# Reordering the first ten tiles and the weight loads of a mixture-of-experts kernel, with a third weight place in its tail

## The edit

Four parts. In the first ten tiles the order on TensorE, VectorE, ScalarE and SyncE changes: norms ahead of copies, transposes one tile further ahead, modulation loads 10 and 11 ahead of tiles 8 and 9. On GpSimd tile 8's shift stands ahead of the first gather. In the main loop `weights_b(u + 1)` stands ahead of the two `slots` instead of behind them. In the tail a third place, laid over the buffers of the tile pipeline (`xt`, `xb`, `xm`, `x1` and part of `h1`, now one tensor), takes every third unit; the units come in three streams, and loads are issued up to three or four units ahead.

```diff
-EVEN = NTB
+THIRD = -(-NTL // 3)
...
+    tail = sb("tail", [128, 13 * D])
+    xt = tail[:, 0:4 * D]
+    xb = tail[:, 4 * D:6 * D]
+    xm = tail[:, 6 * D:8 * D]
+    x1 = tail[:, 8 * D:10 * D]
+    h1 = tail[:, 10 * D:13 * D]
...
     def fold(h):
-        return xm[part[h], 0:D]
+        return x1[part[h], D:2 * D]
+    def place_of(l):
+        return l % 2 if l < NU else (1, 0, 2)[(l - NU) % 3]
+    def loads(l):
+        return sum(place_of(n) == place_of(l) for n in range(l + 1))
+    def before_in_place(l):
+        return max((n for n in range(l) if place_of(n) == place_of(l)), default=None)
...
         def unit(q):
             pe.wait_ge(S["a_hc"], 2 * (j + 1))
-            pe.wait_ge(S["d_WA%d" % (l % 2)], 16 * (l // 2 + 1))
+            pe.wait_ge(S["d_WA%d" % place_of(l)], 16 * loads(l))
...
     def tensor_program(eng):
...
+        raw(10)
         flip(0, 0)
-        raw(10)
+        raw(11)
         for i in range(LEAD):
-            if i < 5:
+            if i + 1 < LEAD:
                 flip(i + 1, 0)
-            if i == 0:
-                raw(11)
             logits_a(i)
             if i:
                 logits_b(i - 1)
             if i == 2:
                 spread_mod(10)
-            if i == 5:
+            if i == 6:
                 rank_group(0)
-            if 5 <= i < LEAD - 1:
-                flip(i + 1, 0)
         logits_b(LEAD - 1)
+        spread_mod(11)
         rank_group(1)
-        spread_mod(11)
         before(LEAD)
         before(LEAD + 1)
+        flip(LEAD, 0)
         before(LEAD + 2)
-        flip(LEAD, 0)
         logits_a(LEAD)
+        logits_b(LEAD)
+        rank(LEAD)
         turn(0, LEAD + 1)
-        logits_b(LEAD)
...
     def scalar_program(eng):
...
         norm(3)
-        copies(0)
         root2(4)
         norm(4)
+        copies(0)
+        root2(5)
+        norm(5)
         copies(1)
         raw_copy(10)
         quarters(0)
-        copies(2)
-        root2(5)
-        norm(5)
-        quarters(1)
-        copies(3)
-        raw_copy(11)
         root2(6)
         norm(6)
+        copies(2)
+        quarters(1)
+        raw_copy(11)
+        root2(7)
+        norm(7)
+        copies(3)
...
     def gpsimd_program(eng):
...
         def weights_a(l):
...
-            if l >= 2:
-                po.wait_ge(S["p_mA"], last(l - 2) + 1)
+            if w == 2 and m is None:
+                po.wait_ge(S["v_x1"], NT)
+                po.wait_ge(S["p_tri"], 2 * NT)
+                po.wait_ge(S["a_z"], NT)
+                for r in range(2):
+                    po.wait_ge(S["d_xs%d" % r], 16 * (NT // 2))
+            elif m is not None:
+                po.wait_ge(S["p_mA"], last(m) + 1)
...
         weights_a(0)
+        shift(LEAD)
         gather(0)
-        shift(LEAD)
         gather(1)
...
             if u == 0:
                 weights_b(u + 1)
                 enlist(s - 1)
+            if 1 <= u and s <= NT:
+                weights_b(u + 1)
             slots(b + 4)
             slots(b + 5)
-            if 1 <= u and s <= NT:
-                weights_b(u + 1)
             weights_a(u + 2)
         put(NF - 2)
         for j in range(NF, NB):
             q = 2 * (j - NF)
-            if q + 1 < NTL:
-                weights_b(load(NF + q + 1))
+            if q:
+                if q + 2 < NTL:
+                    weights_b(load(NF + q + 2))
+            else:
+                weights_b(load(NF + 1))
+                weights_a(load(NF + 2))
+                weights_b(load(NF + 2))
             if j + 2 < NB:
                 gather(j + 2)
+            if j + 4 < NB:
+                slots(j + 4)
             if q:
                 put_unit(q - 1)
             else:
                 put(NF - 1)
-            if q + 2 < NTL:
-                weights_a(load(NF + q + 2))
-            if j + 4 < NB:
-                slots(j + 4)
-            if q + 2 < NTL:
-                weights_b(load(NF + q + 2))
-            put_unit(q)
             if q + 3 < NTL:
                 weights_a(load(NF + q + 3))
+                weights_b(load(NF + q + 3))
+            put_unit(q)
+            if q + 4 < NTL:
+                weights_a(load(NF + q + 4))
...
     for j in range(NTL):
-        order[j] = j // 2 + (j % 2) * EVEN
+        order[j] = j // 3 + (j % 3) * THIRD
```

More of the change, by code:

```diff
@@ L184, in build_nc @@
     rowsI = sb("rowsI", [128, NB], I32)
-    ev = sb("ev", [128, 2 + NL])
+    ev = sb("ev", [128, 3 + NL])
     tb = sb("tb", [128, NTB])
@@ L304, in fold, with W @@
     def fold(h):
-        return xm[part[h], 0:D]
+        return x1[part[h], D:2 * D]
[5 more added lines that the diff above has]
+        return max((n for n in range(l) if place_of(n) == place_of(l)), default=None)
+    def W(l, lo, hi):
+        w = place_of(l)
+        return tail[:, lo:hi] if w == 2 else wsl[:, w * WS + lo:w * WS + hi]
     names = ("p_raw p_bc p_tri p_tr p_lq p_lg p_rk p_T p_mA p_m0 p_mB "
@@ L314, in build_nc @@
              "d_gb d_li d_ls d_L0 d_L1 d_L2 d_L3 d_L4 d_L5 d_L6 d_L7 d_H0 d_H1 d_pad "
-             "d_WA0 d_WA1 d_WB0 d_WB1 d_S0 d_S1").split()
+             "d_WA0 d_WA1 d_WA2 d_WB0 d_WB1 d_WB2 d_S0 d_S1").split()
     S = {n: es.enter_context(nc.semaphore(n)) for n in names}
@@ L459, in unit_product @@
         def unit_product(q, og, k):
-            j, h, w = NF + q // 2, q % 2, load(NF + q) % 2
+            j, h, l = NF + q // 2, q % 2, load(NF + q)
             o = (j % 2) * D + k * 128 + h * UR
@@ L463, in unit_product @@
             return mm(pair(q)[og][g, :], hT[:, o:o + UR],
-                      wsl[:, w * WS + k * D + og * 512: w * WS + k * D + og * 512 + 512],
+                      W(l, k * D + og * 512, k * D + og * 512 + 512),
                       start=(k < 4 and k % 2 == 0), stop=(k >= 4 and k % 2 == 1),
@@ L489, in unit @@
             ins.then_inc(S["p_mA"], 1)
-            pe.wait_ge(S["d_WB%d" % (l % 2)], 16 * (l // 2 + 1))
+            pe.wait_ge(S["d_WB%d" % place_of(l)], 16 * loads(l))
             for k in (4, 6, 5, 7):
@@ L540, in tensor_program @@
             if u == 0:
-                rank(LEAD)
                 flip(s - 1, b + 1)
@@ L863, in schedule @@
             ts(rows[:], cst[:, C_RB:C_RB + NTB], rb[:, 0:1], None, ALU.add).then_inc(sem, 1)
-            evm = ev[:, 2 + NU:2 + NL]
+            evm = ev[:, 3 + NU:3 + NL]
             eng.memset(evm, 0.0).then_inc(sem, 1)
@@ L928, in finish_unit @@
             s, y3 = j % 2, (j % 3) * D
-            p, sem, w = part[h], S["v_o"], load(d) % 2
+            p, sem, l = part[h], S["v_o"], load(d)
             for n in ((j - 3,) if j - 3 < NF else (NF + 2 * (j - 3 - NF) + h,)):
@@ L933, in finish_unit @@
                 o = y3 + og * 512
-                b = w * WS + 8 * D + og * 512
+                b = 8 * D + og * 512
                 ve.wait_ge(S["p_mB" if og else "p_m0"], d + 1)
-                tt(yb[p, o:o + 512], pair(q)[og][p, :], wsl[p, b:b + 512],
+                tt(yb[p, o:o + 512], pair(q)[og][p, :], W(l, b, b + 512)[p, :],
                    ALU.add).then_inc(sem, 1)
@@ L991, in vector_program @@
         scale(LEAD - 2)
-        pick_group(0)
         scale(LEAD - 1)
         shift(LEAD - 2)
+        shift(LEAD - 1)
+        pick_group(0)
+        stats1(LEAD)
         place_group(0)
-        shift(LEAD - 1)
-        stats1(LEAD)
         gb_half(10)
@@ L1002, in vector_program @@
         center(LEAD)
-        gb_half(11)
         place_group(1)
@@ L1006, in vector_program @@
         choose(0)
+        gb_half(11)
         inv1(LEAD + 1)
@@ L1018, in vector_program @@
         scale(LEAD)
+        stats1(LEAD + 3)
         stats2(LEAD + 1)
-        stats1(LEAD + 3)
+        weigh(LEAD + 2)
+        inv1(LEAD + 3)
         inv2(LEAD + 1)
-        scale(LEAD + 1)
-        inv1(LEAD + 3)
-        weigh(LEAD + 2)
         join(LEAD + 2)
         pick(LEAD)
+        scale(LEAD + 1)
         place(LEAD)
@@ L1193, in folds @@
             h, d = q % 2, NF + q
-            ac.wait_ge(S["p_tri"], 2 * NT)
+            for r in range(2):
+                ac.wait_ge(S["d_xs%d" % r], 16 * (NT // 2))
             if q >= 2:
@@ L1246, in scalar_program @@
         quarters(3)
-        root2(7)
-        norm(7)
+        copies(5)
         quarters(4)
-        copies(5)
+        copies(6)
+        quarters(5)
         expo_group(0)
-        quarters(5)
-        copies(6)
+        copies(7)
         quarters(6)
-        copies(7)
         quarters(7)
@@ L1265, in scalar_program @@
         norm(LEAD)
+        copies(LEAD)
+        quarters(LEAD)
+        mean(LEAD + 2)
         root1(LEAD + 3)
@@ L1268, in scalar_program @@
         norm(LEAD + 1)
-        copies(LEAD)
-        quarters(LEAD)
-        mean(LEAD + 2)
+        expo(LEAD)
         hcopies(0)
         gate0(0)
-        expo(LEAD)
         for s in range(LAG, LAG + NU):
@@ L1383, in weights_a @@
         def weights_a(l):
-            s = l % 2
+            w, m = place_of(l), before_in_place(l)
             if l < NU:
```

(19 more changed lines are left out.)

## The computation

```python
mod = (silu(c) @ wmod).reshape(16, 6, 1, 1024)
sa, ca, ga, sb, cb, gb = mod[:, 0], ..., mod[:, 5]
ga = (2 * (ga >= 0) - 1) * maximum(abs(ga), 0.25)      # gb in the same way
h = layernorm(x) * (1 + ca) + sa
x = x + ga * attn(h)           # attn: causal mean, row t is the mean of rows 0..t
h = layernorm(x) * (1 + cb) + sb
x = x + gb * ffn(h)
# ffn: 8 experts, 1024 to 1024, with bias; the softmax of h @ gate_w.T gives two
# experts for each row; out = sum over e of comb[:, e] * (h @ expert_w[e].T + expert_b[e])
```

## Baseline

| | |
|---|---|
| time, median of 3 runs (lowest to highest) | 1485.22 us (1481.64 to 1495.9) |
| profiled execution: its own time | 1476.61 us |
| span of the slowest core, no. 7 (all cores 1436.1 to 1475.0) | 1475.0 us |
| TensorE (PE) busy on core 7 | 1241.1 us, 84% |
| VectorE (DVE), ScalarE (ACT), GpSimd (POOL) busy | 54%, 28%, 45% |
| 260 to 1136 us: DMA engines' busy share, granted clock | 0.86, 0.95 |
| 1136 to 1475 us (tail): DMA engines' busy share, granted clock | 0.61, 0.92 |

### One profiled run, no edit

One profiled execution on the slowest core, in us unless ns is written; L12 is line 12 of the kernel. 1 busy time (PEld: TensorE's weight loads), 2 busy tenths in 40 slices (PEclk: granted clock), 3 DMA queues, 4 the chain that ended last, 5 costly groups with the idle time before them and its releaser, 6 DMA issues.

```text
span 1475.0 us, 16242 instructions; the slowest of 8 cores (1436.1 to 1475.0 us)
## 1 busy us (share of the span) xinstructions
PE 1241.1 (84%) x4492; PEld 551.5 (37%) x4492; DVE 800.9 (54%) x1777; ACT 415.0 (28%) x654; POOL 658.9 (45%) x465
## 2 busy tenths in 40 slices
PE   4746459997899999889899999989989698888995
PEld 1214124443444444334444444434434233232331
DVE  4698736654555555555565565644333345454554
ACT  2334323431332333223333233323111122222221
POOL 0260444544444544454544545544414445454642
PEclk9866669998999999989999999999999899999998
DMA  9995366988898898888889898877778956566362
GB/s 292 333 294 215 73 214 214 220 204 198 216 220 228 229 228 229 226 213 212 230 213 255 227 228 237 212 217 200 202 240 212 357 117 194 175 155 201 48 177 29
DMA packets 58008, 309.17 MB, mean 210 GB/s; under 512 B 17648, under 2 KB 18032, under 8 KB 47664
## 3 DMA queue, kind: packets, MB, share of 16 engines
q0 software_dynamic: 41296, 229.70, 60.8%
q1 hardware_dynamic: 16480, 78.30, 17.0%
q10 hardware_dynamic: 144, 0.13, 0.0%
HBM read 362.21 MB, written 70.16 MB: 293 GB/s over the span
## 4 chain that ended last, share of the span: by engine, by line
DMA 41%; PE 37%; issue 8%; DVE 8%; POOL 4%; ACT 1%; DVEq 0%; another core or an unknown queue 0%; SPq 0%; POOLq 0%; ACTq 0%
DMA slots<-vals,posI 20%; PE ps L430 19%; DMA wsl<-WB,widx 15%; PE ps L463 9%; PE accp L463 4%; DMA home<-x 3%; DMA lt<-slots,rowsI 2%; PE ps L423 2%; POOL lt L1359 1%; POOL out L1423 1%; DVE wsl L657 1%; PE ps L372 1%; POOL slots L1338 1%; DMA home<-h1s,lt 1%; PE accp L359 1%
## 5 line engine op out<-in xcount | busy, mean ns | idle before, releaser
L430 PE MATMUL ps<-wsl,home 128*128 128x512 f32 x1600 | 737.7, 619 | 72.9 <-DMA wsl<-WB,widx 66.9
L430 PEld LDWEIGHTS ps<-wsl,home 128*128 128x128 f32 x1600 | 311.3, 198 | 447.5 <-issue 447.5
L1359 POOL DMA_INDIRECT lt<-slots,rowsI x68 | 73.3, 1079 | 381.2 <-DMA slots<-vals,posI 314.5
L463 PE MATMUL ps<-wsl,home 128*64 128x512 f32 x736 | 172.1, 622 | 26.9 <-DMA wsl<-WB,widx 14.1
L902 DVE SCALAR_TENSOR_TENSOR home<-gb,lt,home 128x1024 f32<-128x1024 f32 x68 | 89.3, 1313 | 165.4 <-ACT home L1180 144.7
L917 DVE TENSOR_TENSOR home<-ps,wsl 128x512 f32<-128x512 f32 x100 | 68.3, 689 | 152.2 <-PE ps L430 130.5
L1338 POOL DMA_INDIRECT slots<-vals,posI x64 | 80.0, 1249 | 122.3 <-DVE vals L807 57.1
L359 PE MATMUL accp<-xm,cst 128*128 128x512 f32 x128 | 73.8, 706 | 42.7 <-DVE xm L646 28.2
L463 PEld LDWEIGHTS ps<-wsl,home 128*64 128x64 f32 x736 | 56.3, 144 | 134.4 <-issue 134.4
L1189 ACT COPY home<-ps 128x512 f32<-128x512 f32 x136 | 73.9, 588 | 112.9 <-PE ps L423 80.8
L463 PE MATMUL accp<-wsl,home 128*64 128x512 f32 x384 | 92.1, 633 | 15.6 <-DMA wsl<-WA,widx 8.0
(11 more groups left out here) (164 smaller groups left out, 1297.5 us busy)
## 6 DMA issues: line engine op xcount, KB each, us to landing
wsl<-wmod SPq DMA_DIRECT2D x12, 2048.0 KB, 21.1
xt<-x SPq DMA_DIRECT2D x24, 512.0 KB, 12.7
out<-x SPq DMA_DIRECT2D x24, 512.0 KB, 8.7
h1s<-h SPq DMA_DIRECT2D x24, 512.0 KB
home<-x SPq DMA_DIRECT2D x8, 512.0 KB, 22.3
h1s<-home SPq DMA_DIRECT2D x8, 512.0 KB
out<-wsl SPq DMA_DIRECT2D x6, 512.0 KB, 10.0
lt<-slots,rowsI POOLq DMA_INDIRECT x68
```

Source lines behind the costliest of these rows:

```text
L430: return mm(bank(j, og)[:, :], hT[:, s * D + k * 128: s * D + (k + 1) * 128], wsl[:, w * WS + k * D + og * 512: w * WS + k * D + og * 512 ...
L463: return mm(pair(q)[og][g, :], hT[:, o:o + UR], wsl[:, w * WS + k * D + og * 512: w * WS + k * D + og * 512 + 512], start=(k < 4 and k % 2 ...
L1359: eng.indirect_dma_start(out=lt[:, (j % 8) * 4:(j % 8) * 4 + 4], out_offset=None, in_=lst[:, :], in_offset=IndirectOffsetOnAxis(rowsI[:, j ...
```

## Forecast, written ahead of the run

The prediction took TensorE to set the end almost everywhere behind the first 200 us, so its waits count. Sum: 1485 - 60 (loop) - 20 (tail) - 2 (first ten tiles), about 1403 us, range 1378 to 1446 us.

## Measured

Faster: a run takes 3.6% less time than it did.

| | before | after |
|---|---|---|
| time, median of 4 runs (lowest to highest) | 1486.59 us (1481.64 to 1495.9) | 1447.74 us (1428.91 to 1459.73) |
| ratio, 95% interval | | 0.964 (0.9539 to 0.9741) |
| profiled execution: its own time | 1476.61 us | 1439.33 us |
| span of the slowest core (all cores) | 1475.0 us (1436.1 to 1475.0) | 1437.7 us (1414.9 to 1437.7) |
| TensorE busy on core 7 | 1241.1 us, 84% | 1242.9 us, 86% |

The ratio of the medians alone is 0.974; every ratio with an interval in this document leaves out disturbed executions (here 1456.15 and 1459.73 us of the changed kernel, on the second chip also some in which the four cores of one die had a mean clock near 0.8), so the medians of all executions that stand beside it do not divide to it. Core 7 is the slowest in both profiles, with a gain of 37.3 us. The forecast was 1403 us.

A forecast was written before the change was run, and what follows sets the result against it.

The forecast's parts named there:

- The load is issued early enough: Main loop: second-half load issued some 10 us earlier per step, more than TensorE's waits of 3.7 us on average.
- 60 us in the loop: Main loop, 260 to 1136 us: 60 us gained from the 94 us ceiling, as some loads land later on busier DMA.
- ceiling of 94 us: Main loop: 66.9 us of waits for second halves plus 27 us of slow clock behind 18 waits.
- 20 us in the tail: Tail: third place hides a load behind two units instead of one; 20 us gained with the clock, from 31.6 us waits.
- 2 us in the first ten tiles: First ten tiles: new order moves short waits by a few us, first gather waits for tile 8's shift; 2 us gained.
- counter-case of about 1515 us: Main loop: GpSimd's shift and gathers late, 1 to 2 us more in each of 25 steps; slower by over 1%: 0.06.

## Review

### Why the direction was right and the size too large

**The main cause.** The kernel became faster (ratio 0.964, 0.9539 to 0.9741) because in the main loop the load of an expert's second weight half is issued ahead of two list reads instead of behind them and behind GpSimd's wait for list writes. With this exchange alone, in the kernel before, the ratio was 0.9798 (0.9702 to 0.9894) on a second chip, where the whole change had 0.978; with it alone taken back out of the changed kernel the ratio was 0.9988 (0.9945 to 1.003). The traces say the same: on the mean of eight cores TensorE waited 60.3 us for second halves in the loop before and 1.1 us after. (The loop runs from the first product of a full block to the first unit of the tail.) Like against like, on the second chip, cores 2 to 7 took 867.2 us for the loop with the load moved and 898.1 us with the loop of the kernel before, none of them with a stretch of low clock in it.

The forecast was 82 us off 1485 us: 60 in the loop, 20 in the tail, 2 in the first ten tiles. The traced executions differ by 37.3 us on the slowest core, and by 33 us on the mean core, where the loop got 34.7 us shorter.

**The load is issued early enough: right.** The forecast read that the load took 14 us from issue to use, that the waits were 3.7 us each, and that a lead of 10 us covers them. In the step read after the change the load was issued 22.9 us ahead of its use, and one wait of 2.8 us was left of 66.9 us on core 7.

**60 us in the loop: too much; it was 35.** The forecast took a ceiling of 94 us, 66.9 us of waits and 27 us of slow clock behind them, and marked it down to 60 us because some loads would land later on a busier DMA. That is not what took the rest: of the waits for weights 1.1 us was left on the mean core. Two other things did.

*New waits, 25 us.* The forecast named as its strongest counter-case that gathers and shift come late on GpSimd, but gave it no share in the sum. It happened in part: TensorE's waits for GpSimd's shift of the tile (its last addition to h) rose from 3.2 to 27.8 us on the mean core. The mechanism is a queue behind a queue. The list reads are now issued 2 us behind a load of 2.5 MB and land 13.6 us after issue (median, core 7; 11.0 to 14.9 us on the five other cores for which the trace gives it, and 2.9 to 3.2 us in the kernel before on cores 0 to 3). GpSimd's gather waits for them, 167.1 us on core 7 where it had waited 1.3 us before, and the scatters, list writes and the shift behind it in program order move with it. The Trainium skill, DMA: Bandwidth & Descriptors, section "Two DMAs through the same engine are not ordered", says that within one queue of one DMA engine descriptors start in order; the late landing of small reads behind a large load agrees. With the shift moved ahead of the list writes, on the second chip, these waits halved (19.8 to 10.5 us), which shows that program order makes at least half of them; the time was the same, 1408.18 us against 1408.97 us.

*The clock, nothing won.* In the kernel before, the clock dipped behind each wait for weights: added over windows of 20 us between 220 and 1060 us as (1 - granted clock) x 20, the loss was 35 us on the mean core. After the change these dips came to 15 us, so 20 us were won, against the 27 us in the forecast's ceiling. But six of the eight cores now had one stretch of some 150 us at 0.81 of 2.4 GHz (1.95 GHz, between the levels of 1.2 and 2.4 GHz), with TensorE busy throughout and nothing waited for; none of the eight had one before. Counted in the same windows that is 22 us on the mean core. The matmuls show the balance: those of the full blocks were busy 737.7 us on core 7 before and 739.7 us after, and TensorE's busy time in the loop went from 847.8 to 852.0 us on the mean core. Not all of the 22 us is time: cores 4 and 5, without a stretch, waited 36.6 us for it, the six others 24.9 us, and their loop was only 8.6 us shorter (882.2 against 890.8 us). The Trainium skill, TensorE: Matmul & The Clock Gate, section "Seeing it yourself", describes a peak-current limiter that takes a whole die to 13/16 of the full clock once a third core on it runs dense matmuls, and holds it there while the load lasts. 13/16 is 0.81, so the level agrees. The rest does not: in this trace it came on pairs of cores (0 and 1 from about 720 us, 2 and 3 from 240, 6 and 7 from 600, 4 and 5 not at all) and ended while TensorE was still fully busy, and the measurement decides. Whether it is that limiter no run here shows.

So the loop's sum is 59.2 us of waits for second halves gone, 24.7 us of new waits for the shift, 4.2 us of other waits gone, and 4.2 us more of busy time: 34.5 us, and the loop was 34.7 us shorter.

**20 us in the tail: missed; it was 1.** The tail took 335.2 us before and 334.2 us after. The forecast held that a load could hide behind two units of work instead of one. Two units are 14 us, and the loads that matter do not come alone. At the start of the tail three or four follow each other: from 1099 to 1154 us core 7 has its DMA engines 0.97 busy at 315 GB/s, and four units take 55 us instead of 28. Later, loads still come in pairs: for the unit that began at 1203 us the second half was issued at 1186.28 and used at 1209.62, 23.3 us, and the next unit waited too. And three streams through the sorted experts need more loads: core 7 moved 313.88 MB instead of 309.17, and one expert's weights are 128 x 9216 x 4 bytes, 4.72 MB, so exactly one more. By the same count four other cores had one or two more, and three had none; the tail of those three got 6.8 us shorter on average, that of the five 2.4 us longer. On core 7 TensorE waited at the last units, up to 3.2 us, and the last scatters came late: from the last matmul to the end it was 21.9 us instead of 16.5. With the third place and the tail's new order alone, on the second chip, the ratio was 1.0019 (0.9973 to 1.0065). What there was to win is known: with all loads of the tail left out, on the second chip, it takes 277.6 us, 55.5 us less than with them.

**2 us in the first ten tiles: wrong sign.** The first product of a full block starts at 200.2 us instead of 197.5 on the mean core. On the second chip the two kernels with the old order had it at 192.4 and 193.3 us, the four with the new one at 196.2 to 197.1: 3 to 4 us later. On core 7 the first gather, now behind the shift of tile 8, is issued at 186.0 instead of 185.1 us. Which of the moves makes up the rest was not tried.

**The counter-case of about 1515 us**, in which gathers and shift come late on GpSimd and TensorE waits for them, had the right place and the right price, 1 us in each of the 25 steps; but it counted no gain beside it, and the old waits were gone at the same time.

**What stays open.** The ratio of 0.964 stands for some 53 us, and the traced executions differ by 37.3 us; the rest lies in executions that were not traced. That the gain is larger on the first chip (3.6%) than on the second (2.2%) is not shown by the times, whose intervals overlap. What sets off a stretch at 0.81, and on which pair of cores, was not isolated; it also appeared in the changed kernel with the load put back behind the list reads, so it does not belong to the moved load alone.

### What to carry to other kernels

When a wait is removed by moving a large load ahead of small transfers in one queue, look at once at who waits for the small ones, and at the slack of what stands behind that wait in program order; charge it in the sum instead of only naming it. A third buffer did little for loads that came in bursts, with the DMA engines 0.97 busy; so count bytes and loads first, and mind that more streams through sorted work can need more loads. Don't count the clock behind removed waits as gain without a row that shows that a busier TensorE keeps its full clock.

### What the runs showed of the hardware that was not expected

- A third level of the granted clock, 0.81, in stretches of 140 to 160 us on a busy TensorE. It was seen in six of the eight traced executions, always on both cores of a pair (0/1, 2/3, 4/5, 6/7), sometimes on several pairs at once (cores 2 to 7 from 220 us on with the shift ahead of the list writes), and at most once for a pair. Where it began varied from 220 to 1200 us. It takes some 28 us of clock (an estimate, 150 x 0.19), but the cores hit in the loop of the whole change were only 9 to 12 us slower there than the others, and they waited less for the shift (loops of 890.8 against 882.2 us on the first chip, 870.2 against 858.0 on the second).
- The same kernel takes 1487 us in the first measurement and 1447 us in the later ones, by all signs on another chip, and the kernels with the load behind the list reads differ in how long TensorE waits for second halves, 60 against 28 to 40 us.
- With the load ahead, the DMA engines were 0.92 busy in the loop on the mean core (0.85 before), and the weight loads still landed in time: for them a share above 0.9 was not yet a limit. The small list reads issued behind them landed later, 13.6 us after issue on core 7.
